# First normalisation and first key half of the later tiles moved from VectorE to ScalarE and GpSimd

## The diff under test

For tiles 5 to 19, 1/sqrt(var+eps) and the scaled negative mean are made on GpSimd, and ScalarE writes the normalised tile with them as scale and bias. The first key half (k0) of these tiles is copied from PSUM to SBUF by ScalarE, and GpSimd does both multiplications of the rotation from there (`pool_rope`), then the addition as before. The normalised feed-forward inputs 0 to 4 go the same way (GpSimd for the scale and the mean, ScalarE for the tile). Drains between GpSimd's small operations become waits on semaphores. The slot numbers stay as they are.

```diff
...
@@ -553,6 +556,8 @@
                         if t >= 4:
                             done = "k1" if t - 4 < QT0 else "q1"
                             sync.wait_ge(empty_sem(done, t - 4), empty_cnt(done, t - 4))
+                            if t - 4 >= XR:
+                                sync.wait_ge(S["nat"], rope_no(t - 4, 0) + 1)
                         sync.dma_start(out=tabs[:, (t % 4) * 128:(t % 4) * 128 + 128],
                                        in_=d_tabs[:, t * 128:(t + 1) * 128]).then_inc(tabsem(t), 16)
                     t = tile_at(n, "spill")
@@ -900,19 +905,12 @@
                     ve.wait_ge(S["x2"], i + 1)
                 else:
                     ve.wait_ge(S["ld%d" % ((i - 5) % 5)], 16 * ((i - 5) // 5 + 1))
-                if i >= 7:
-                    ve.wait_ge(S["nb3"], i - 6)
+                if i >= 2:
+                    ve.wait_ge(S["nb3"], i - 1)
                 ve.bn_stats(stat2(st3, i, 0, 6), x2_tile(i)[:, 0:512])
                 ve.bn_stats(stat2(st3, i, 6, 6), x2_tile(i)[:, 512:1024])
                 ve.drain()
                 ve.bn_aggr(stat2(st3, i, 12, 2), stat2(st3, i, 0, 12)).then_inc(S["mv3"], 1)
-
-            def norm3(ve, i):
-                ve.wait_ge(S["rstd3"], i + 1)
-                if i >= 1:
-                    ve.wait_ge(S["mm"], mm_no("tx", i - 1))
-                ve.tensor_scalar(xl2_part(i, 0, 1024), x2_tile(i), stat2(st3, i, 12, 1),
-                                 stat2(st3, i, 14, 1), ALU.subtract, ALU.mult).then_inc(S["xl2"], 1)
 
             def mix_chunk(ve, u):
 
@@ -1040,16 +1038,19 @@
                         if t is not None:
                             if i == 0:
                                 ve.wait_ge(tabsem(t), 16 * (t // 4 + 1))
-                            rope(ve, kind, t, i)
+                            if i > 0 or t < XR:
+                                rope(ve, kind, t, i)
                     t = tile_at(n, "stats1")
                     if t is not None:
                         ve.wait_ge(xsem(t), 16 * (t // XR + 1))
+                        if t >= XR + 2:
+                            ve.wait_ge(S["nb1"], t - XR - 1)
                         ve.bn_stats(stat(st1, t, 0, 6), x_tile(t)[:, 0:512])
                         ve.bn_stats(stat(st1, t, 6, 6), x_tile(t)[:, 512:1024])
                         ve.drain()
                         ve.bn_aggr(stat(st1, t, 12, 2), stat(st1, t, 0, 12)).then_inc(S["mv1"], 1)
                     t = tile_at(n, "norm1")
-                    if t is not None:
+                    if t is not None and t < XR:
                         ve.wait_ge(S["rstd1"], t + 1)
                         if t >= 2:
                             ve.wait_ge(S["mm"], mm_no("x", t - 2))
@@ -1065,9 +1066,6 @@
                         ve.bn_stats(stat(st2, t, 6, 6), t1[:, 512:1024])
                         ve.drain()
                         ve.bn_aggr(stat(st2, t, 12, 2), stat(st2, t, 0, 12)).then_inc(S["mv2"], 1)
-                    i = tile_at(n, "norm3")
-                    if i is not None and i < 5:
-                        norm3(ve, i)
                     i = tile_at(n, "stats3")
                     if i is not None:
                         stats3(ve, i)
@@ -1153,6 +1151,14 @@
                     at = head_at(n, EX_LAG)
                     if at is not None:
                         exps(sc, *at)
+                    t = tile_at(n, "k0")
+                    if t is not None and t >= XR:
+                        no = rope_no(t, 0)
+                        col = mm_col("k0", t)
+                        sc.wait_ge(S["nat"], no - 1)
+                        sc.wait_ge(S["mm"], mm_no("k0", t))
+                        sc.activation(tmpA[:, (no % 2) * 512:(no % 2) * 512 + 512], PSf[:, col:col + 512],
+                                      AF.Copy).then_inc(empty_sem("k0", t), 1)
                     t = tile_at(n, "x")
                     if t is not None:
                         col = 2 * mm_col("x", t)
@@ -1211,22 +1217,26 @@
                     if i is not None:
                         x2T_out(sc, i)
                     i = tile_at(n, "norm3")
-                    if i is not None and i >= 5:
-                        sc.wait_ge(S["nb3"], i - 4)
+                    if i is not None:
+                        sc.wait_ge(S["nb3"], i + 1)
                         if i >= 7:
                             turned(sc, i - 2)
-                        else:
+                        elif 1 <= i < 5:
+                            sc.wait_ge(S["mm"], mm_no("tx", i - 1))
+                        elif i >= 5:
                             sc.wait_ge(S["mm"], mm_no("qt", NT - 1))
                         sc.activation(xl2_part(i, 0, 1024), x2_tile(i), AF.Identity, bias=stat2(st3, i, 15, 1),
                                       scale=stat2(st3, i, 14, 1)).then_inc(S["xl2"], 1)
                     t = tile_at(n, "rstd1")
-                    if t is not None:
+                    if t is not None and t < XR:
                         sc.wait_ge(S["mv1"], t + 1)
                         rstd_of(sc, st1, t, "rstd1")
-                    i = tile_at(n, "rstd3")
-                    if i is not None and i < 5:
-                        sc.wait_ge(S["mv3"], i + 1)
-                        rstd_of(sc, st3, i, "rstd3")
+                    t = tile_at(n, "norm1")
+                    if t is not None and t >= XR:
+                        sc.wait_ge(S["nb1"], t - XR + 1)
+                        sc.wait_ge(S["mm"], mm_no("x", t - 2))
+                        sc.activation(xln[:, (t % 2) * 1024:(t % 2) * 1024 + 1024], x_tile(t), AF.Identity,
+                                      bias=stat(st1, t, 15, 1), scale=stat(st1, t, 14, 1)).then_inc(S["xln"], 1)
                     g = tile_at(n, "t2")
                     if g is not None:
                         fo = (g % 2) * 1024 + (SPLIT if g == 15 else 0)
@@ -1238,12 +1248,25 @@
                         sc.activation(ffb[:, fo:end], ffb[:, fo:end], AF.Identity,
                                       bias=stat2(st4, g, 15, 1), scale=stat2(st4, g, 14, 1)).then_inc(S["t2"], 1)
 
-            def rstd_pool(gp, tab, done):
-
-                gp.tensor_scalar(tab[:, 14:15], tab[:, 13:14], EPS, 1.0, ALU.add, ALU.mult)
-                gp.drain()
+            def pool_rope(gp, t, toff):
+
+                tb = (t % 4) * 128
+                gp.tensor_tensor(bass.AP(tmpAB, 1024 + toff, [[2048, 128], [64, 8], [32, 2], [1, 32]]),
+                                 bass.AP(tmpAB, toff + 32, [[2048, 128], [64, 8], [-32, 2], [1, 32]]),
+                                 bass.AP(tabs, tb + 64, [[512, 128], [0, 8], [32, 2], [1, 32]]), ALU.mult).then_inc(S["krot"], 1)
+                gp.wait_ge(S["krot"], 2 * (t - XR) + 1)
+                gp.tensor_tensor(bass.AP(tmpAB, toff, [[2048, 128], [64, 8], [32, 2], [1, 32]]),
+                                 bass.AP(tmpAB, toff, [[2048, 128], [64, 8], [32, 2], [1, 32]]),
+                                 bass.AP(tabs, tb, [[512, 128], [0, 8], [0, 2], [1, 32]]),
+                                 ALU.mult).then_inc(S["krot"], 1)
+                gp.wait_ge(S["krot"], 2 * (t - XR) + 2)
+
+            def rstd_pool(gp, tab, done, count):
+
+                gp.tensor_scalar(tab[:, 14:15], tab[:, 13:14], EPS, 1.0, ALU.add, ALU.mult).then_inc(S["pvar"], 1)
+                gp.wait_ge(S["pvar"], next(pvars))
                 gp.tensor_tensor(tab[:, 14:15], tab[:, 14:15], CH, ALU.pow).then_inc(S[done], 1)
-                gp.drain()
+                gp.wait_ge(S[done], count)
 
             def scaled_mean(gp, tab, done):
 
@@ -1273,6 +1296,9 @@
                             toff = (no % 2) * 512
                             dst = knat if i < 2 and t != 1 else qnat
                             gp.wait_ge(empty_sem(kind, t), empty_cnt(kind, t))
+                            if i == 0 and t >= XR:
+                                gp.wait_ge(tabsem(t), 16 * (t // 4 + 1))
+                                pool_rope(gp, t, toff)
                             if i == 0 and t > 1:
                                 gp.wait_ge(S["mm"], mm_no("kt", 0 if t == 2 else t - 1))
                             if i == 2:
@@ -1282,13 +1308,20 @@
                     t = tile_at(n, "nb2")
                     if t is not None:
                         gp.wait_ge(S["mv2"], t - QT0 + 1)
-                        rstd_pool(gp, stat(st2, t, 0, 16), "rstd2")
+                        rstd_pool(gp, stat(st2, t, 0, 16), "rstd2", t - QT0 + 1)
                         scaled_mean(gp, stat(st2, t, 0, 16), "nb2")
+                    t = tile_at(n, "rstd1")
+                    if t is not None and t >= XR:
+                        gp.wait_ge(S["mv1"], t + 1)
+                        gp.wait_ge(S["xln"], t - 1)
+                        rstd_pool(gp, stat(st1, t, 0, 16), "rstd1", t + 1)
+                        scaled_mean(gp, stat(st1, t, 0, 16), "nb1")
                     i = tile_at(n, "rstd3")
```

(11 more changed lines are left out.)

## What the kernel has to compute

```python
def _layernorm(x, axis=-1, eps=1e-5):
    m = jnp.mean(x, axis=axis, keepdims=True)
    v = jnp.var(x, axis=axis, keepdims=True)
    return (x - m) / jnp.sqrt(v + eps)

def _L0_attn_ref(x, w_qkv, w_out):            # x is (4, 4096, 1024), 16 heads of 64
    qkv = x @ w_qkv
    q, k, v = jnp.split(qkv, 3, axis=-1)
    q, k, v = (to_heads(q), to_heads(k), to_heads(v))
    q = q * cos + _rotate_half(q) * sin
    k = k * cos + _rotate_half(k) * sin
    scores = jnp.einsum('bhqd,bhkd->bhqk', q, k) / np.sqrt(HEAD_DIM)
    mask = (idx[:, None] >= idx[None, :]) & (idx[:, None] - idx[None, :] < 512)
    scores = jnp.where(mask[None, None], scores, jnp.finfo(scores.dtype).min)
    attn = jax.nn.softmax(scores, axis=-1)
    out = jnp.einsum('bhqk,bhkd->bhqd', attn, v)
    out = out.transpose(0, 2, 1, 3).reshape(B, L, D)
    return out @ w_out

def _L0_ffn_ref(x, ...):                      # x_prev is x shifted by one row
    xr = mu_r * x + (1.0 - mu_r) * x_prev
    xk = mu_k * x + (1.0 - mu_k) * x_prev
    r = sigmoid(xr @ W_r.T)
    return r * (square(relu(xk @ W_k.T)) @ W_v.T)

x = x + _layernorm(_L0_attn_ref(_layernorm(x), w_qkv, w_out))
x = x + _layernorm(_L0_ffn_ref(_layernorm(x), W_r, W_k, W_v, mu_r, mu_k))
```

## Where the time went without the edit

| what | value |
|---|---|
| median of 3 runs | 670.99 us (670.14 to 671.74) |
| the profiled execution's own time | 669.41 us |
| span of the profiled execution, slowest core | 667.7 us |
| spans of the 8 cores | 662.5 to 667.7 us |
| granted TensorE clock, mean | 0.979 to 0.985 |
| TensorE busy | 593.4 us (89%) |
| VectorE busy | 521.1 us (78%) |
| ScalarE busy | 469.8 us (70%) |
| GpSimd busy | 338.1 us (51%) |

### Profiler output for the unedited kernel

How to read it: one execution, slowest core, us unless ns; L and a number is a source line. 1 busy time by engine, 2 the same in 40 slices (tenths; PEclk the granted TensorE clock), 3 DMA queues, 4 the chain that set the end, 5 groups by cost and what they waited for, 6 DMA issues and landing times.

```text
span 667.7 us, 15840 instructions; the slowest of 8 cores (662.5 to 667.7 us)
## 1 busy us (share of the span) xinstructions
PE 593.4 (89%) x4498; PEld 315.4 (47%) x4584; DVE 521.1 (78%) x1070; ACT 469.8 (70%) x914; POOL 338.1 (51%) x380
## 2 busy tenths in 40 slices
PE   0878999999999999999999999999859899999993
PEld 0444445555555555555555555545424344444441
DVE  3584498999999998999999898888507949877244
ACT  2234689779789789779878878978943484864722
POOL 3473021543433534855765664572205999787013
PEclk9988999999999999999999999999879999999997
DMA  6999999989999999999998997799996645742314
GB/s 158 164 191 161 158 191 133 198 154 181 164 181 163 168 180 178 180 169 172 185 192 143 200 170 156 138 218 236 225 294 202 158 137 175 209 159 81 114 58 158
DMA packets 215411, 114.36 MB, mean 171 GB/s; under 512 B 194080, under 2 KB 197408, under 8 KB 214944
## 3 DMA queue, kind: packets, MB, share of 16 engines
q1 hardware_dynamic: 210208, 98.67, 71.2%
q0 software_dynamic: 5120, 14.68, 15.4%
HBM read 62.99 MB, written 23.59 MB: 130 GB/s over the span
## 4 chain that ended last, share of the span: by engine, by line
PE 55%; issue 10%; DVE 7%; DMA 7%; ACT 7%; SPq 5%; DVEq 3%; ACTq 3%; POOL 1%; POOLq 1%
PE PS L637 20%; PE PS L814 7%; PE PS L828 7%; PE PS L696 6%; PE PS L843 5%; DMA PT<-Pn 4%; PE PS L713 3%; ACT Pn L1115 3%; SPq L528 3%; ACTq L1098 3%; PE PS L650 3%; PE PS L783 2%; PE PS L630 2%; DVE sneg L877 2%; DMA wbig<-wff 1%
## 5 line engine op out<-in xcount | busy, mean ns | idle before, releaser
L1115 ACT ACTIVATE Pn<-sneg,nm 128x640 bf16<-128x640 f32 (+1 forms) x272 | 220.9, 816 | 44.5 <-DVE nm L877 44.4
L877 DVE CUSTOM_DVE_ANT_0 sneg<-PS,mqs 128x640 f32<-128x640 f32 (+1 forms) x272 | 214.0, 811 | 29.7 <-PE PS L696 25.7
L637 PE MATMUL PS<-wbig,xll 128*128 128x512 bf16 x737 | 177.4, 379 | 8.1 <-ACT t L1199 2.0
L1280 POOL TENSOR_TENSOR kqnat<-tmpAB 128x512 bf16<-128x512 f32 x74 | 94.1, 1274 | 94.2 <-DVE tmpAB L858 91.9
L637 PEld LDWEIGHTS PS<-wbig,xll 128*128 128x128 bf16 x768 | 69.7, 97 | 86.4 <-issue 13.1
L1243 POOL TENSOR_SCALAR st<-st 128x1 f32<-128x1 f32 x45 | 14.1, 312 | 187.8 <-DVE st L1067 118.6
L696 PE MATMUL PS<-kT,qEO 128*128 128x128 bf16 (+3 forms) x637 | 107.0, 274 | 1.3 <-DVE nm L877 0.2
L713 PE MATMUL PS<-v_nat,PT 128*128 128x64 bf16 x1344 | 61.9, 194 | 10.5 <-DVE nm L877 8.7
L713 PEld LDWEIGHTS PS<-v_nat,PT 128*128 128x128 bf16 x1344 | 53.8, 98 | 31.0 <-issue 17.4
L696 PEld LDWEIGHTS PS<-kT,qEO 128*128 128x128 bf16 x656 | 50.9, 98 | 26.1 <-issue 2.5
L783 PE MATMUL PS<-wout_b,oTs 128*128 128x512 bf16 x258 | 61.6, 379 | 0.8
(11 more groups left out here) (106 smaller groups left out, 935.5 us busy)
## 6 DMA issues: line engine op xcount, KB each, us to landing
xb<-x_ext SPq DMA_DIRECT2D x20, 512.0 KB, 5.7
x2spill<-xb SPq DMA_DIRECT2D x17, 512.0 KB, 5.9
wbig<-wqkv POOLq DMA_DIRECT2D x12, 512.0 KB, 22.9
wbig<-wff SPq DMA_DIRECT2D x12, 512.0 KB, 7.8
kT<-x2spill SPq DMA_DIRECT2D x9, 512.0 KB, 6.4
out<-kT SPq DMA_DIRECT2D x9, 512.0 KB, 2.7
tmpAB<-x2spill SPq DMA_DIRECT2D x7, 512.0 KB, 5.5
v_nat<-x2spill SPq DMA_DIRECT2D x7, 512.0 KB, 7.2
```

Source lines behind the costliest of these rows:

```text
L637: last = pe.matmul(PSf[:, col:col + 512], xlt_part(t, c * 128, 128), wslice(base, c, lo, 512), start=(c == 0), stop=(c == 7))
L877: ve.tensor_tensor_reduce(out=sneg[:, dst + lo:dst + 640], in0=PSf[:, col + lo:col + 640], in1=mqs[:, mcol + lo:mcol + 640], scale=-0.125, ...
L1115: sc.activation(Pn[:, dst + lo:dst + 640], sneg[:, src + lo:src + 640], AF.Exp, bias=nm[:, hc:hc + 1], scale=-1.0, accum_out=rs[:, hc:hc + ...
L1280: gp.tensor_tensor(dst[:, (i % 2) * 512:(i % 2) * 512 + 512], tmpA[:, toff:toff + 512], tmpB[:, toff:toff + 512], ALU.add).then_inc(S["nat ...
```

## Forecast, written ahead of the run

TensorE and VectorE, both near full where attention and tile products overlap, were taken as the bound. A 12 us gain, about half eaten by the longer key half and normalisation, left 6 us: 671.0 to 665.0 us, range 652 to 680.

## Measured

Run time went up by 7.7%.

The changed kernel took 722.6 us, median of 4 runs, against 671.0 us before: a ratio of 1.0765, 95% interval 1.0747 to 1.0784. The change costs 51.6 us.

What follows compares the result with a forecast made beforehand.

Steps and rivals of the forecast that it cites:

- What bounds the stretch: Where attention and tile products overlap: TensorE and VectorE both near full, about 94 us of 100, at clock 1.00.
- What gets free: TensorE's waits for row maxima (3.3 us) and rotated halves (3.4 us) in 200 us, scaled to 12 us over 366 us.
- the price of the longer way of the key half: First key half, tiles 5 to 19: 1.8 us longer; with normalisation behind GpSimd's queue, eats about half the gain.
- The other side: GpSimd late with key half and scale, ScalarE stops, TensorE loses 1.3 us per tile: 679 us; slower 0.30.

## Afterwards

### Why the prediction was wrong

The main cause of the measured 51.6 us is that the first key half, rotated by GpSimd, reaches TensorE and frees its temporary buffer too late. TensorE waits for it at the key transposes and VectorE at the rotation of q0, up to 3.5 and 3.6 us a tile, side by side. With the key half alone moved the kernel took 715.6 us, 45 us more than before; with it given back to VectorE and all the rest of the change kept, 686.5 us, so 36 of the 51.6 us come back; with one of GpSimd's two multiplications left out, 692.6 us. In tiles 6 to 10 of a kernel in which both waits were taken away, with GpSimd doing the same work, a tile took 26.8 us instead of 28.1, and 26.2 with the key half on VectorE. In the later tiles, which lose more, both waits were not taken away, and the same cause is argued from the waits.

**What bounds the stretch: right.** TensorE and VectorE were both near full, 94 us of 100 each, and the change took 2.5 us of work a tile from VectorE. **What gets free: overrated.** The forecast put 12 us on the path, from TensorE's waits for row maxima and rotated halves. TensorE's wait for row maxima ahead of the products with v did fall, from 8.7 to 3.1 us over the whole kernel. But with the key half given back, and VectorE still relieved of the normalisation, it was 7.1 us, so most of the fall is not shown to be a gain: TensorE stood elsewhere instead. Its wait for rotated halves rose from 3.4 to 19.9 us in 200 us. Even with the key half back on VectorE, which then was busy 86 us of 100, the kernel was 16 us slower than before.

**The step that failed: the price of the longer way of the key half.** It was taken as "1.8 us longer" (a copy of about 0.6 us and 2.5 us on GpSimd instead of 1.4 us on VectorE), and this and the normalisation behind GpSimd's queue were to eat about half of a 12 us gain together. The durations in it were right: GpSimd's multiplication was estimated at 1.27 us and takes 1.28, ScalarE's copy at 0.6 us and takes 0.59. Wrong was to treat them as a lengthening off to the side. Before the change GpSimd added k0 while VectorE was rotating the next half, and in the tile looked at the key transposes began 0.15 us after GpSimd's last addition for them; there was no slack to put 1.8 us into. Behind GpSimd's k0 now stand k1's addition and, through the shared buffer, VectorE's rotation of q0, the row maxima and with them ScalarE's exponentials. With the key half alone moved tiles 6 to 19 took 28.1 us on average instead of 24.8, 3.3 us more, and the kernel 45 us more, where the forecast let 6 us be eaten. The Trainium skill, "GPSIMD Engine Reference", section "Engine selection", puts an elementwise operation with two inputs at about twice VectorE's time on GpSimd. This case's trace agrees, 1.28 against 0.69 us, and the loss was not in that factor but in where the operation stood.

**The other side was named rightly and sized wrongly.** The way to a slower kernel that the forecast named was that GpSimd hands over the key half and the scale late and that TensorE loses 1.3 us a tile, 679 us. From 200 to 400 us TensorE stood 19.9 us for GpSimd's halves in seven tiles, 2.8 us a tile, and the time was 722.6 us. VectorE's own wait for the shared buffer was not in it. ScalarE's stop for the scale, which that sentence put beside it, is the smaller part: the rest of the change without the key half costs 16 us. In that kernel VectorE waited 11.6 us in 200 for exponentials (0.5 before) and 9.8 us for scores (2.2 before), and TensorE 3.7 us for the normalised tile. Whether ScalarE's 1.24 us for the normalisation or GpSimd's late scale does it stays open: an attempt to bring the scale forward by putting GpSimd's residual addition behind it made a new wait, ScalarE for that addition, 7.6 us in 200, and took 693.0 us. The feed-forward inputs and the waits that replaced the drains, which came with the change too, were not measured apart.

**Not in the forecast at all: the clock.** It reckoned with a granted clock of 1.00. After one stand of 3.25 us the clock was 0.50 for about six us, and the product behind it took 3.62 instead of 1.89 us. After seven of the nine stands of 2.29 us or more at the key transposes the clock was below 1.00, and after two it was not. Over the whole kernel the clock's mean was 0.962 to 0.975 instead of 0.979 to 0.985.

**Half a cause does not show when it is taken away alone.** With k0 in a buffer of its own in tiles 5 to 10 VectorE no longer waited and those tiles took 27.8 us, as good as unchanged, since TensorE still stood at the transposes. With the transposes two slots later in all tiles, and the buffer shared, TensorE did not stand there, but at the next scores, 2.98 us, because VectorE was in its wait; the kernel took 753.6 us. Both edits with the transposes two slots later left 27.5 us a tile, 2.8 us less than the later transposes alone (30.3 us), but with a wait of 1.2 us a tile for a PSUM bank that the later transposes had brought, as they had in the 753.6 us kernel; with the transposes one slot later still, behind the product v0, that wait was gone and a tile took 26.8 us.

### What to carry to other kernels

A busy share says how much an engine could do, not when: before moving a step to a slower engine, follow its result to the next step of every engine that waits for it, the reader and also whoever reuses its buffer, and compare the added delay with the idle time that the timeline shows there. If it shows none, expect the delay to be paid in every tile, whatever the relieved engine has gained; here it was estimated at 1.8 us, and a tile took 3.3 us more. When a wait is taken away and the time does not move, look for a second wait on the same late event before dropping the cause, and look at which buffer or bank the edit itself has shifted.

### What the runs showed of the hardware

A stand of TensorE can cost twice. In the changed kernel it stood 3.25 us and then worked at a granted clock of 0.50, the 1.2 GHz level, for some six us: a product of 8 matmuls took 3.62 us instead of 1.89. Of the changed kernel's 14 stands of over 1.2 us at the key transposes (tiles 6 to 19), the five of 1.23 to 1.74 us left the clock at 1.00. Of the nine of 2.29 to 3.50 us seven were followed by a lower clock, the one of 2.29 us too (its product took 2.84 us), and two were not, one of 2.64 and one of 3.23 us. With the key half alone moved, all nine stands of 2.60 us or more were followed by a lower clock. With one of GpSimd's multiplications left out, no stand at the key transposes of these tiles was longer than 1.9 us, and the clock stayed at 1.00 behind each. So the length of the stand alone does not say what the clock will do. The Trainium skill, "TensorE: Matmul & The Clock Gate", section "The HAM clock gate", describes a gate that halves the array's clock by how busy it has recently been, with only these two levels; the trace agrees, 0.50 after the stand of 3.25 us and 1.00 before it.
